# Layer 1 as one list of pieces that all engines follow, with one batch's work placed under the other batch's top-16

### Which function is being tuned?

```python
h = _ln(x) * (1 + sc_msa) + sh_msa
x = x + _self_attn(h, ...) * g_msa          # windows of 64, 16 heads of 8
h = _ln(x) * (1 + sc_mca) + sh_mca
scores = jnp.einsum('bqhd,bkhd->bhqk', q, k) / jnp.sqrt(8.0)
top_s, top_i = jax.lax.top_k(scores, 16)
attn = jax.nn.softmax(top_s, axis=-1)       # then the gathered v, and w_co
x = x + (cross attention) * g_mca
h = _ln(x) * (1 + sc_mlp) + sh_mlp
u = h @ w_m1 + b_m1
a, b = (u[..., :HID], u[..., HID:])
x = x + (jax.nn.silu(a) * b @ w_m2 + b_m2) * g_mlp
```

### What was edited?

One string, ORDER, lists all pieces of layer 1. Each engine walks through the list and does the pieces it has a part in. A piece with "<" is done at that place by TensorE alone, and with ">" by the other engines. Letters: a, v projections; x, y window maxima; E, F, G windows (scores, times v, turn and divide); o, p, s, S, n, N, t, q output turn, projection with residual, and the steps of a layer norm and the query projection; Q, A, B, C, D, d, K, T a half of the top-16; V, U cross-attention times v and its turn; m, w, g, r the MLP. In the new order batch 1's windows (E40 on) and its layer norm stand under batch 0's halves, and batch 0's MLP stands under batch 1's halves, one chunk of 128 hidden units a half. Batch 1's output projection, layer norm and MLP are cut in two parts, tiles 0 to 2 and tile 3. For batch 0 the silu is made of a tanh and a scaled copy on ScalarE and two GpSimd operations (w). Gate and value halves of the MLP share one two-bank room. The scores of the cross-attention in both layers read 32 of the 128 partitions a matmul, against keys (kown) that hold only a group's own rows, instead of all 128 partitions against a wider block (kblk). The last tile's store is shared by two queues. Layer 0 is otherwise the same code, written out without the layer loop.

```diff
+ORDER = """
+    a00 a01 a02 a03 n310 v0 x000 x001 x010 x011 t310 x020 x021 x030 x031 y0 a10 a11 a12 a13 v1
+    E00 E01 E10 E11 F0 x100 E20 E21 F1 G0 x101 E30 E31 F2 G1 x110 F3 G2 x111 G3 o200 x120 x121 p300 s400 S400 x130
+    n400 N400 x131 t400 y1 q0 Q0
+    Q1 A0 B0 d0 E40 E41 C0 D0 F4
+    K0 Q2 G4< E50 A1 B1 G4> d1 E51 T0 F5 C1 D1
+    K1 Q3 G5< E60 A2 B2 G5> d2 E61 T1 F6 C2 D2 V0<
+    K2 V0> Q4 U0< G6< E70 A3 B3 U0> G6> d3 E71 T2 F7 C3 D3
+    K3 Q5 G7< A4 B4 G7> d4 T3 o210 C4 D4 V1<
+    K4 V1> Q6 U1< p310< A5 B5 U1> p310> s410 d5 S410 T4 C5 D5 n410
+    K5 Q7 t410 A6 B6 d6 N410 T5 q1< C6 D6 q1> V2<
+    K6 V2> Q8 U2< A7 B7 U2> d7 T6 C7 D7
+    K7 Q9 A8 B8 d8 T7 C8 D8 V3<
+    K8 V3> Q10 U3< A9 B9 U3> d9 T8 o300 C9 D9
+    K9 Q11 p400< A10 p400> s500 S500 B10 d10 T9 C10 n500 D10 V4< t500<
+    K10 V4> t500> Q12 m000< U4< A11 B11 m000> d11 w000 N500 T10 C11 U4> D11 g000
+    K11 Q13 m001< A12 B12 m001> d12 w001 T11 C12 D12 g001 V5<
+    K12 V5> Q14 m002< U5< A13 B13 m002> d13 w002 T12 C13 U5> D13 g002
+    K13 Q15 m003< A14 B14 m003> d14 w003 T13 C14 D14 g003 V6<
+    K14 V6> U6< r00< A15 B15 U6> C15 r00> d15 T14 o311 D15
+    K15 p411 s511 S511 T15 n511 N511 V7 t511 U7 m110 g110 o312 m111 g111 p412 s512 S512 m112 g112 n512 N512 m113 g113 t512
+    m120 g120 m121 g121 m122 g122 m123 g123 r11 r12
+    """
+
...
+TILES = [(0, NT), (0, NT - 1), (NT - 1, 1)]
+
+
+def layer1(side):
+
+    for item in ORDER.split():
+        if item[-1] == ("<" if side == ">" else ">"):
+            continue
+        digits = item[1:].rstrip("<>")
+        if item[0] in "ABCDQKTVUd":
+            yield item[0], (int(digits),)
+        else:
+            yield item[0], tuple(int(c) for c in digits)
+
+
...
+        elif kind == "x":
+            use("W1" if topk else "W", "maxw", *at)
...
+        elif kind == "E":
+            use("W1" if topk else "W", "sT", 1, *at)
...
+        elif kind == "Q":
+            topk = True
+            use("W0", "sc", 1, at[0])
...
-                wait_read(sp, "out", 5, b)
-                sp.dma_start(out[b, SHIFT:SHIFT + (NT - 1) * P, :].rearrange("(i p) c -> p i c", p=P),
-                             x[:, b, 0:NT - 1, :]).then_inc(s_out, 16)
-                sp.dma_start(out[b, SHIFT + (NT - 1) * P:N, :], x[0:P - SHIFT, b, NT - 1, :]).then_inc(s_out, 16)
-                sp.dma_start(out[b, 0:SHIFT, :], x[P - SHIFT:P, b, NT - 1, :]).then_inc(s_out, 16)
-            sp.wait_ge(s_out, 16 * 3 * B)
+            store(sp, 0, 0)
+            store(sp, 1, 1)
+            store(sp, 1, 2, first=True)
...
-
-                pool.wait_ge(s_const, 4)
-                wait_read(pool, "kc", layer)
-                if layer:
-                    wait_read(pool, "out", 1, B - 1)
-                for b in range(B):
-                    pool.tensor_tensor(kblk[:, b, :, :], kcT[:, layer, b, :].unsqueeze(1).broadcast_to([P, H, S]),
-                                       mask16[:, :].unsqueeze(2).broadcast_to([P, H, S]), ALU.mult)\
-                        .then_inc(s_kblk, 1)
+            def own_keys():
+
+                pool.wait_ge(s_mask4, 1)
+                for l2 in range(2):
+                    wait_read(pool, "kc", l2)
+                    pool.tensor_tensor(kown[:, l2, :, :, :], kcT[:, l2, :, :].unsqueeze(2).broadcast_to([P, B, G, S]),
+                                       mask4[:, :].unsqueeze(1).unsqueeze(3).broadcast_to([P, B, G, S]), ALU.mult)\
+                        .then_inc(s_kown, 1)
 
...
+            def keep_taken(e):
+                k = e % 2
                 pool.wait_ge(s_ex, HALVES + 2 * (e + 1))
...
-            add_bias(5, 0)
-            ln_rstd(5, 1)
-            add_bias(5, 1)
+
+            def swish(b, c):
+
+                pool.wait_ge(s_half, c + 1)
+                pool.tensor_tensor(sa[b][c % 2], sa[b][c % 2], gT[:, b, c, :], ALU.mult).then_inc(s_swish, 1)
+                pool.wait_ge(s_swish, 2 * c + 1)
+                pool.tensor_tensor(gT[:, b, c, :], sa[b][c % 2], gT[:, b, c, :], ALU.add).then_inc(s_swish, 1)
...
+            def silu_out(b, p, c):
+
+                i0, ni = TILES[p]
+                own = slice(i0 * P, (i0 + ni) * P)
+                ps = read_room(act, "m", b, p, c)[:, own]
+                v = VECS["L1_b_m1"] + c
+                if b == 0:
+                    if c >= 2:
+                        act.wait_ge(s_swish, 2 * (c - 1))
+                    act.activation(sa[0][c % 2], ps, ACT.Tanh, scale=0.5, bias=half_b[:, c:c + 1])
+                    act.activation(gT[:, 0, c, :], ps, ACT.Identity, scale=0.5, bias=half_b[:, c:c + 1])\
+                        .then_inc(s_half, 1)
+                else:
+                    if c >= 2:
+                        wait_read(act, "m", b, p, c - 2)
+                    act.activation(sa[b][c % 2][:, own], ps, ACT.Silu, bias=cols[:, v:v + 1]).then_inc(s_silu, 1)
+
...
...
+            def gate_mul(b, p, c):
+
+                i0, ni = TILES[p]
+                own = slice(i0 * P, (i0 + ni) * P)
                 v = VECS["L1_b_m1"] + NC_ + c
-                ps = read_room(dve, "mlpb", b, c)
...
+                ps = read_room(dve, "m", b, p, c)[:, N + i0 * P:N + (i0 + ni) * P]
+                if b == 0:
+                    dve.wait_ge(s_swish, 2 * (c + 1))
+                    swished = gT[:, 0, c, :]
                 else:
+                    dve.wait_ge(s_silu, NC_ * (p - 1) + c + 1)
+                    swished = sa[b][c % 2][:, own]
+                freed(dve.scalar_tensor_tensor(out=gT[:, b, c, own], in0=ps, scalar=cols[:, v:v + 1],
+                                               in1=swished, op0=ALU.add, op1=ALU.mult), "m", b, p, c)
...
-                    pe.wait_ge(s_kblk, B * layer + b + 1)
-                kb = kblk[:, b, :, :].rearrange("p h s -> p (h s)")
+                    pe.wait_ge(s_kown, layer + 1)
+                kb = kown[:, layer, b, :, :].rearrange("p k s -> p (k s)")
                 ps = open_room(pe, "sc", layer, e)
                 for a in range(2):
-                    c0 = S * (HH * (e % 2) + HH // 2 * a)
-                    last = pe.matmul(ps[:, 512 * a:512 * a + HH // 2 * S], qf[:, b, i * P:(i + 1) * P],
-                                     kb[:, c0:c0 + HH // 2 * S], start=True, stop=True)
+                    r = 2 * (e % 2) + a
+                    rows = slice(QUAD * r, QUAD * (r + 1))
+                    last = pe.matmul(ps[:, 512 * a:512 * a + G * S], qf[rows, b, i * P:(i + 1) * P], kb[rows, :],
+                                     start=True, stop=True)
                 filled(last, "sc", layer, e)
...
+            def mlp_in_pair(b, p, c):
+                i0, ni = TILES[p]
+                own = slice(i0 * P, (i0 + ni) * P)
+                pe.wait_ge(s_w["wm1"], 16)
+                wait_read(pe, "lnT", *part_key(5, b, p))
+                ps = open_room(pe, "m", b, p, c)
+                for n in range(2):
+                    at = n * HID + c * P
+                    last = pe.matmul(ps[:, n * N + i0 * P:n * N + (i0 + ni) * P], W["wm1"][:, at:at + P], hT[:, b, own],
+                                     start=True, stop=True)
+                filled(last, "m", b, p, c)
```

More of the change, by code:

```diff
@@ L105, in rooms_in_turns @@
     use("M", "mods", 0)
-    for layer in range(2):
-        for b in range(B):
[L108 to L205, removed]
@@ new lines, in rooms_in_turns @@
+    for b in range(B):
+        use("M", "lnT", 0, b)
+    for b in range(B):
+        use("M", "qkv", 0, b, "q")
+        use("X", "qkv", 0, b, "k")
+    use("W", "wide", 2)
+    for b in range(B):
+        use("W", "qkv", 0, b, "v")
+    use("M", "ctxT")
+    for l2 in range(2):
+        use("M", "kc", l2)
+        use("M", "vc", l2)
+    for t in range(STEPS):
+        j = t - LOOK - 1
+        for q in range(NT):
+            if t < HEADS:
+                use("Y", "max", t, q)
+            if q < 2 and 0 <= t - LOOK < UNITS:
+                use("W", "sT", 0, t - LOOK, q)
+            if q == 1 and t % G == 0 and 1 <= t // G <= B * NG:
+                use("Y", "mT", 0, t // G - 1)
+            if q == 2 and j % NT == 0 and 0 <= j < UNITS:
+                use("M0", "pv", 0, j // NT)
+        if t == 1:
+            use("M0", "mods", 1)
+        elif t < 4:
+            use("M0", "gates", max(t - 1, 0))
+        if j > 0 and j % NT == 0:
+            use("Y", "pvT", 0, j // NT - 1)
+        for at, key in ((T_OUT, ("oT", 0, 0)), (T_OUT + 2, ("out", 0, 0)),
+                        (T_OUT + 5, ("lnT", 1, 0)), (T_OUT + 7, ("qc", 0, 0))):
+            if t == at:
+                use("Y", *key)
@@ new lines, in rooms_in_turns @@
+    use("M", "oT", 1, 1)
+    use("M", "out", 1, 1)
+    use("M", "out", 2, 0)
+    use("M", "lnT", 2, 1)
+    for c in range(NC_):
+        use("X", "mlp", 0, 1, c)
+    use("W", "lnT", 3, 0)
+    use("M", "out", 2, 1)
+    topk, last = False, False
+    for kind, at in layer1("<"):
+        if kind == "a":
+            use("M", "qkv", 1, at[0], "q", at[1])
+            if at[1] < 2:
```

(252 more changed lines are left out.)

897 lines of the change are left out of this document (368 added, 529 removed).

### What did one profiled run look like?

How to read it: one execution, slowest core, us unless ns; L and a number is a source line. 1 busy time by engine, 2 the same in 40 slices (tenths; PEclk the granted TensorE clock), 3 DMA queues, 4 the chain that set the end, 5 groups by cost and what they waited for, 6 DMA issues and landing times.

```text
span 456.1 us, 8978 instructions
## 1 busy us (share of the span) xinstructions
PE 360.9 (79%) x3320; PEld 214.0 (47%) x3320; DVE 304.4 (67%) x1288; ACT 201.5 (44%) x300; POOL 110.5 (24%) x136
## 2 busy tenths in 40 slices
PE   0858999999989978899978889767584566675885
PEld 0736323233333156677655467653363344454464
DVE  4386978999996065666238362245989999997342
ACT  1141037766647835666531114322453455654411
POOL 8045500004420021001025100021443544444020
PEclk9988559999999998999999575767877877776999
DMA  7326141113000000000000000000000000000000
GB/s 199 72 92 184 35 135 54 54 55 87 3 1 3 0 1 2 1 2 1 0 1 2 5 1 7 4 1 1 1 1 1 1 2 1 1 1 1 0 24 25
DMA packets 10811, 12.16 MB, mean 27 GB/s; under 512 B 2378, under 2 KB 9103, under 8 KB 10767
## 3 DMA queue, kind: packets, MB, share of 16 engines
q1 hardware_dynamic: 10469, 11.55, 8.9%
q0 software_dynamic: 256, 0.01, 0.0%
q10 hardware_dynamic: 42, 0.01, 0.0%
HBM read 8.69 MB, written 2.62 MB: 25 GB/s over the span
## 4 chain that ended last, share of the span: by engine, by line
PE 55%; DVE 29%; ACT 7%; issue 5%; POOL 1%; DMA 1%; SPq 1%; ACTq 0%; DVEq 0%
PE psum L1366 6%; PE psum L1426 5%; PE psum L1394 5%; PE psum L1379 5%; DVE left L1196 4%; DVE left L1203 4%; DVE mx L1141 4%; PE psum L1528 3%; DVE top L1193 3%; PE psum L1267 3%; DVE top L1200 3%; PE psum L1437 3%; PE psum L1465 2%; PE psum L1409 2%; PE psum L1495 2%
## 5 line engine op out<-in xcount | busy, mean ns | idle before, releaser
L1141 DVE TENSOR_REDUCE mx<-psum 128x1 f32<-128x512 f32 x128 | 80.2, 681 | 8.2 <-PE psum L1366 8.1
L742 ACT ACTIVATE big<-psum 128x1024 f32<-128x1024 f32 x64 | 62.3, 1022 | 39.4 <-PE psum L1379 39.1
L1366 PE MATMUL psum<-KS,QS 72*128 72x512 bf16 x128 | 50.5, 429 | 4.4 <-DVE mx L1141 3.6
L1426 PE MATMUL psum<-kblk,qf 128*128 128x308 f32 x128 | 46.6, 496 | 1.1 <-DVE qf L1074 0.8
L566 POOL TENSOR_TENSOR rstd<-vareps,minus_half 128x4 f32<-128x4 f32 x12 | 12.2, 1020 | 145.5 <-DVE vareps L912 145.4
L1437 PE MATMUL psum<-ident,pr 128*77 128x128 f32 x256 | 39.3, 304 | 10.3 <-POOL pr L683 10.3
L1437 PEld LDWEIGHTS psum<-ident,pr 128*77 128x77 f32 x256 | 35.1, 170 | 18.3 <-POOL pr L683 13.8
L1379 PE MATMUL psum<-QS,KS 75*128 75x512 bf16 x128 | 39.6, 397 | 0.4
L683 POOL TENSOR_TENSOR pr<-pr,early 128x616 f32<-128x616 f32 x16 | 23.9, 1492 | 55.9 <-ACT early L852 35.0
L1394 PE MATMUL psum<-big,V 128*9 128x512 f32 x256 | 34.3, 609 | 0.5 <-ACT big L742 0.5
L1366 PEld LDWEIGHTS psum<-KS,QS 72*128 72x128 bf16 x128 | 11.8, 102 | 46.0 <-DVE mx L1141 24.2
(11 more groups left out here) (198 smaller groups left out, 656.5 us busy)
## 6 DMA issues: line engine op xcount, KB each, us to landing
QS<-scr_q SPq DMA_DIRECT2D x8, 288.0 KB
KS<-scr_k SPq DMA_DIRECT2D x8, 288.0 KB
scr_q<-qp SPq DMA_DIRECT2D x2, 384.0 KB, 2.7
scr_k<-kp SPq DMA_DIRECT2D x2, 384.0 KB, 3.3
early<-in_L_xcond_w_ada_dram SPq DMA_DIRECT2D x1, 576.0 KB, 9.8
wmlp<-in_L_xcond_W_mlp_dram SPq DMA_DIRECT2D x2, 256.0 KB, 3.7
scr_k<-kp SPq DMA_DIRECT2D x2, 256.0 KB, 3.5
wm<-in_L_xcond_w_m_dram SPq DMA_DIRECT2D x1, 512.0 KB, 4.1
```

Source lines behind the costliest of these rows:

```text
L742: freed(act.activation(pT[:, u % 2, 1024 * half:1024 * (half + 1)], ps, ACT.Exp), "sT", 0, u, half)
L1141: freed(dve.tensor_reduce(mx[:, n % 3, NT * hh + q:NT * hh + q + 1], ps, AX_X, ALU.max), "max", t, q)
L1366: filled(pe.matmul(ps, QS[b][0:ROWS, h, q * P:(q + 1) * P], KS[b][0:ROWS, h, :], start=True, stop=True), "max", j, q)
L1426: last = pe.matmul(ps[:, 512 * a:512 * a + HH // 2 * S], qf[:, b, i * P:(i + 1) * P], kb[:, c0:c0 + HH // 2 * S], start=True, stop=True)
```

### What were the times without the change?

| | |
|---|---|
| median of three runs | 457.19 us |
| the profiled execution | 457.88 us |
| its span in the profile | 456.1 us |
| TensorE matmul busy | 360.9 us (79%) |
| VectorE busy | 304.4 us (67%) |
| ScalarE busy | 201.5 us (44%) |
| GpSimd busy | 110.5 us (24%) |
| chain that ended last, TensorE and VectorE | 55% and 29% |

### What was predicted before the run?

In layer 1 TensorE and latencies set the end until 312.5 us, VectorE until 415.9 us, then a 40.2 us tail. Sum: 457 - 12 + 4 - 16 - 3 = 430 us, 8 in 10 between 421 and 442.

### What happened to the run time?

Change in run time: -3.8%.

The kernel after takes 454.49 us in the median of 20 executions (439.29 to 462.35), the kernel before 457.68 us (20 executions, 455.0 to 460.57). The comparison takes the fast executions of each kernel alone and gives a ratio of 0.9622, 95% interval 0.9566 to 0.9679, which is 440.4 us; in the kernel after these are only 2 of the 20 (439.29 and 440.80 us, mean granted clock 0.875 and 0.876). The other 18 take 450 to 462 us at a mean clock of 0.807 to 0.845. The kernel before has no such spread. The experiments show most of what makes it.

What follows compares the result with a forecast made beforehand.

Steps and rivals of the forecast that it cites:

- Head, 12 us less: Layer 1 ahead of the first half: four window steps of batch 1 removed, some 9 us; half its maxima hidden, about 3.
- Middle, 4 us more: Layer 1's 103.4 us middle: VectorE receives two window divisions and four gate products, loses most idle time; 4 us more.
- Tail, 16 us less: Behind the last half: batch 0's MLP gone, batch 1's output product mostly earlier, one tile in final chain; 24 us for 40.2.
- Layer 0, 3 us less, and room on TensorE in the middle: Layer 0's score matmuls, partly on its path: about 3 us less; middle: TensorE 9.96 of 15 us busy, scores maybe half of 26.7.
- The way to end slower: TensorE at falling clock or GpSimd makes VectorE wait 2 us in each of 16 halves; about 459 us; slower 0.04.

### Why the prediction held, and which of its terms were wrong

The forecast was 430 us: 12 us less ahead of the first top-16 half, 4 us more in the halves, 16 us less behind them, and 3 us less in layer 0. By the ratio of the comparison, 0.962, the kernel takes 440.4 us, inside the stated range of 421 to 442; the median of all its executions is 454.49 us, outside it. That the range held is in part luck: it rests on 2 of 20 executions, and the other 18 lie above it. Of the 27 us that were forecast, 17 came in these two. In what follows, the head is the stretch from the last product of layer 0 to the first copy of top-16 scores, the middle goes on until VectorE ends the last half, and the tail to the end. A narrow score matmul reads 32 partitions and a wide one 128.

**The cause of the gain is the new order of layer 1.** With the score matmuls of before put back and only the new order left, the kernel took 443.30 us against 456.46 us of before on the same chip. In its profiled execution the head is 12.0 us shorter than in before (64.9 for 76.9 us), the tail 13.3 us shorter (26.9 for 40.2) and the middle 12.2 us longer (115.6 for 103.4).

**The cause of the loss in the median, and of the spread, is the narrow score matmul.** The kernel after takes 454.49 us in the median, 11.2 us more than with the wide scores back in both layers (about 1 us of it is that before, too, took 457.68 us beside the one and 456.46 us beside the other). All four executions with wide scores in both layers take 442.10 to 445.67 us, and 18 of the 20 with narrow ones over 450 us; the two others, at 439.29 and 440.80 us, are faster than all four. Narrow scores alone, put into the kernel before, made it 6.3 us slower in the median (462.75 us for 456.46). With wide scores in layer 0 alone the kernel took 445.29 us. In the profiled execution of after the granted clock is 0.50 from 190 to 213 us, in before and with wide scores 1.00, and layer 0's last product starts at 246.35 us for 235.68 (236.51 to 239.61 us in the kernels with wide scores in layer 0 and the new order). This accounts for 7 to 10 us of the one execution of after that was profiled; where the other long ones lose their time no trace shows, but their mean clocks are low too (0.807 to 0.845, against 0.875 and 0.876 in the two short ones).

Point by point:

- *Head, 12 us less.* Right in size: 12.0 us with the wide scores, 14.6 us in the profiled execution of after, and 16 to 17 us in three more kernels with the same head, whose layer 0 ended later by 1.8 to 3.1 us. That the four window steps of batch 1 give 9 us of it and its maxima 3 us was not measured apart.
- *Middle, 4 us more.* The largest miss: 12.2 us with wide scores, 18.4 us in the profiled execution of after. The step counted VectorE's own new operations and assumed that its idle time would shrink, from a window in which it was 0.32 of 15 us. It grew: with wide scores and the new order VectorE is idle 9.9 us of the middle for 4.1 in before, and busy 105.7 us for 99.3. Batch 0's MLP is 9.0 us of the middle (putting it behind the last half again brought the middle from 115.6 to 106.6 us), and only about 3 us of those are its four gate products (0.76 us each); without it VectorE was idle 4.7 us. Most of the rest comes with the chunks, one a half in one PSUM room: a round through TensorE, ScalarE, GpSimd and VectorE took 6.95 to 8.65 us, where the bare top-16 work of a half takes 5.6 us. Which engine of the round costs the time is not settled. With the two GpSimd operations left out, which leaves the silu incomplete, the gate products followed each other in 6.23 and 6.71 us, but the kernel took 443.24 us for 443.30, with times 8 us apart, and in its fastest execution VectorE waited 3.5 us for batch 0's output product instead.
- *Tail, 16 us less.* Mis-sized by 2.7 us: 13.3 us less. The placement of batch 0's MLP matters most in it, since with that MLP last the tail was 40.4 us, as long as before. The two other reasons that the step gave, batch 1's output product done earlier and one tile in the final chain, were still in place there and brought no shorter tail by themselves; at a mean clock of 0.84 in that tail for 0.92 in before, what they save was not seen apart. On balance the placement is worth 4.7 us (448.04 us without it for 443.30), in the profiled executions 13.5 us in the tail for 9.0 us in the middle.
- *Layer 0, 3 us less, and room on TensorE in the middle.* The step that failed outright. It held that narrow matmuls may run side by side in half of the time, and left the clock out. At 2.4 GHz a half's scores took 0.72 us for 1.04, not half; and where the clock held, in one execution of before with narrow scores, layer 0 gained nothing (236.15 us for 235.68): a round of two halves took 5.58 us for 5.75, as the chain runs mostly through ScalarE and the turns. Where it fell, the scores took 1.33 us, the eight turns 1.92 us for 0.87, and TensorE alone made the chain.
- *The way to end slower* was TensorE at a falling clock making VectorE wait in every half, at 459 us. Its mechanism is there in part: TensorE's clock did fall, but most of the loss that a trace shows is in layer 0, where no top-16 work waits. Three of the 20 executions took 459 us or more. It named the single PSUM room of the scores and the order of the list as the reason, and the runs show the narrow score matmuls themselves instead.

The Trainium skill, "TensorE: Matmul & The Clock Gate", section "Why this matters for your kernels", says that a matmul over 32 rows takes as long as one over 128, and that matmuls in different row groups run at the same time. The trace agrees with the first (the shortest narrow one took 417 ns, the shortest wide one 422 ns) and in part with the second: two of them took 0.72 us where one after the other took 1.04. The same page, Part 1, says that the granted clock follows how busy TensorE has been. The falls agree with it in part: both in after stand close to the end of a wait of TensorE (2.77 and 1.31 us), but before with narrow scores alone waited the same 1.31 us and kept 1.00. The long stay at 0.50 does not agree by the busy time in these records: TensorE was busy 15.00 of 15.00 us at a clock of 0.50 with narrow scores, and 14.85 of 15.00 us at 1.00 with wide ones, and the measurement decides.

### What carries over to other kernels?

Before making a matmul narrower on a stretch that runs at full clock, look at the granted clock after the change and over many executions, not only at the matmul's own duration: 0.3 us won a half cost about 10 us in the median here. Work placed under a bound engine costs more than its own operations on that engine if it goes round several engines through one PSUM room; compare its round with the engine's own period (6.95 to 8.65 us against 5.6 us, or 6.4 us with the gate product). And when one change has two parts that act on different stretches, time each alone, since here a loss of 11 us hid most of a gain of 13.

### What did the runs show of the hardware?

Matmuls over 32 partitions in the place of those over 128 can keep TensorE's granted clock at 0.50 in a stretch where the engine has hardly a gap. In layer 0's cross-attention TensorE waits 2.6 us (wide scores) or 2.8 us (narrow ones) for ScalarE, at about 170 us. In all seven profiled executions the clock falls to 0.50 close to the end of that wait, from 1 us before it to 2 us behind it. It stays low for 3.5 us in each of the five with wide scores in layer 0, and for 6.9 us in both with narrow ones: between 172 and 182 us the mean clock is 0.83 in each of the five and 0.66 in each of the two.

A second, shorter wait stands at about 188 us. Here are this wait in before, in the kernel before with narrow scores alone, and in after:

```profile
187.47 0.89 PE L1449 MATMUL psum<-big,vc 77*9 77x128 f32 x16 [1.15 <-ACT big L862]
188.77 0.89 PE L1451 MATMUL psum<-big,vc 77*9 77x128 f32 x16 [1.31 <-ACT big L861]
189.01 0.94 PE L1566 MATMUL psum<-big,vc 77*9 77x128 f32 x16 [1.31 <-ACT big L845]
```

The clock fell behind it in after alone, at 189.7 us, and came back at 213.6 us, with TensorE busy all of the time between; in the profiled execution of before with narrow scores alone it stayed at 1.00 behind a wait of the same 1.31 us. What decides in one execution whether the clock falls there was not found. The narrow matmuls also run in pairs and make both waits some 0.16 us longer (the second 1.31 us for 1.15); which of the three, the 32 partitions, the pairs or the longer waits, acts on the clock, these runs do not tell. The kernel's time varies by 23 us with narrow scores and the new order (439.29 to 462.35 us in 20 executions), where wide scores in both layers give 442.10 to 445.67 us in four. Once the clock has fallen, the work on the chain takes longer and TensorE has no gap left (15.00 of 15.00 us). It came back before the cross-attention was over: the narrow scores at 217.41 us took 0.72 us again.
